# Two score banks and three projection banks in both 64-wide attentions, and the second attention's exponentials per head

## The chip, the cores and the metric

The kernel runs on one core of a Trainium2 chip. The core has five engines that run side by side, each through its own list of instructions in order: TensorE (PE in the profile, PEld for its weight loads) multiplies matrices into eight PSUM banks, VectorE (DVE), ScalarE (ACT) and GpSimd (POOL) work on tiles, and SyncE (SP) starts most DMA transfers. They wait for each other by semaphores alone. The metric is the device time of one execution in microseconds (us), lower is better.

## The reference, cut to what matters

A network of four layers, each an attention and a mixture of experts, over 8 sequences of 128 tokens with 128 features. The keys and values come from 8 contexts of 77 tokens. The change is in the attentions of the first two layers, which have 16 heads of 64:

```
layer 0:  Q, K, V = x Wq, c Wk, c Wv;  Q, K = rope(Q), rope(K)
          scores = (Q / 8) K^T, -1e9 where the mask is 0;  out = (softmax(scores) V) Wo
layer 1:  scores = (Q K^T) * 64^-0.5, no mask;  out = softmax(scores) V
          out = relu(out w_out1) w_out2, then a normalization with gamma
```

## The kernel before

Everything stays in SBUF; each layer's attention runs over the eight sequences (batches), software-pipelined in steps. `Attention` holds the order of one step as a list of slots, and `rounds` walks every engine through the same list, each engine doing its own share of a slot. A step has four ticks, one for each group of four heads. S are the scores of a group (TensorE, `L772`), X its exponentials (ScalarE, `L969` or `L974`), T the transposes of its probabilities (`L780`, copied to SBUF by ScalarE, `L979`), A the attended values (`L787`, copied by ScalarE, `L983`), F a projection for the next batch. In the second attention Z is the output projection (`L735`) with a ReLU copy on ScalarE and Y a second, small one; in the first Y is the output projection. The list, with the group number, and a prime where the slot still belongs to the batch before:

```
tick 0:  S0  N3'  q0  T2'  X0  k0  A1'
tick 1:  S1  N0   q1  T3'  X1  A2'
tick 2:  S2  N1   k1  T0   X2  A3'
tick 3:  S3  N2   Z' (second attention)  v0  T1  X3  v1  A0  Y'
```

VectorE does the soft-max's row work in the slot S: in it, it takes the scores out of the bank, finds their maximum, and inverts the sums and divides the exponentials (`L871`) of the group before. In the first attention it adds the mask's bias while it copies the scores to `sc` (`L885`), which frees the bank; ScalarE then takes four exponentials, one a head, each with the maximum as its bias and the row sum as accumulator output. In the second, VectorE takes the maximum from the bank (`L897`), subtracts it into `sc` (`L901`), which frees the bank, ScalarE takes one exponential of all four heads, and VectorE adds the rows up (`L863`).

Each slot has a PSUM bank by its kind: bank 0 for all S, 1 for T, 2 for A, 3 for Z and Y, and 4 to 7 for the projections F by their number modulo four. Before TensorE fills a bank it waits until the last user's reader has taken it. The projections are read by ScalarE (v, and q in the second attention) or by VectorE: in the first attention q and k go through two products with sine and cosine (`L847`), the second of which frees the bank, a shuffle (`L850`) and a sum on GpSimd (`L1016`, `L1025`); in the second attention VectorE copies k twice (`L857`). Ahead of the first step all engines run the projections k0 and k1 "of batch -1" (they hold keys of the first batch) and q0, k0, q1, k1, v0, v1 of batch 0.

The attention stages are written out in full, with no hardware loop; a step of the list serves the scores of batch s and the end of batch s - 1. The last two steps have few or no projections, and VectorE begins the next normalization in them.

Of the kernel before, what the change touches and what calls it, by code (L numbers as in the profile page):

```python
# [8 lines left out]
ALU = mybir.AluOpType  # L9
# [4 lines left out]
S = 128  # L14
D = 128
K = 77
# [33 lines left out]
class Attention:  # L50
# [5 lines left out]


    BANK = {"S": (0,), "T": (1,), "A": (2,), "R": (3,), "Z": (3,), "Y": (3,), "F": (4, 5, 6, 7)}
    PROJECTED = BANK["F"]

    def __init__(self, fills, dh, scale, masked, hidden, spread, start):
        self.fills, self.dh, self.scale, self.masked = fills, dh, scale, masked
        self.wide = dh == 64
        self.slots = []
        left = list(range(len(fills)))
        late = {}

        def due(kind, n, group, ticks, place):
            tick = group + ticks
            late.setdefault((tick % NG, place), []).append((kind, n, tick // NG))  # L70

        for g in range(NG):
            due("X", g, g, 0, 3)
            due("N", g, g, 1, 1)
            due("T", g, g, 2, 2)
            due("A", g, g, 3, 4)
        if hidden:
            due("Z", 0, 3, 4, 1)
        due("Y", 0, 3, 4, 5)
        for tick in range(NG):  # L80
            self.slots.append(("S", tick, 0))
            for place in range(1, 6):
                self.slots += late.get((tick, place), [])
                if place in (1, 3, 5):
                    n = (spread[tick] + (5 - place) // 2) // 3
                    self.slots += [("F", left.pop(0), -1) for _ in range(n)]
        assert not left and max(s[2] for s in self.slots) == 1
        self.start = list(start)
        self.ahead = [f for f, (kind, _) in enumerate(fills) if kind == "k"]
        self.first = [sum(self.bank(("F", f)) == k for f in self.ahead + list(range(len(fills)))) for k in range(8)]  # L90
        self.each = [sum(self.bank(s) == k for s in self.slots) for k in range(8)]
# [41 lines left out]
def build(nc, A, out):  # L133
    ctx = ExitStack()
    with ctx:
# [696 lines left out]
        def mha_vector(v, c, n):  # L832
# [25 lines left out]
                                      bank[p_, 0:4 * K].rearrange("p (n b t) -> p b n t", n=2, b=2)).then_inc(done, 1)  # L858


            def add_up(g, b):
                v.wait_ge(sem(f"probs{n}"), NG * b + (g + 1))
                v.tensor_reduce(total[:, g, :], pr[:, g, :, :], AX_X, ALU.add).then_inc(sem(f"sum{n}"), 1)  # L863

            def invert(g, b):
                v.wait_ge(sem(f"sum{n}" if n == 1 else f"probs{n}"), NG * b + (g + 1))
                v.reciprocal(rc[:, g, :], total[:, g, :]).then_inc(sem(f"inverse{n}"), 1)

            def divide(g, b):
# [4 lines left out]
            def work(kind, g, b, j):  # L874
                if kind == "S":
# [7 lines left out]
                    if m.masked:  # L883
                        bias = (bias0 if n == 0 else bias3)[:, bass.ds(b, 1), :].to_broadcast([S, G, K])
                        v.tensor_tensor(group, raw, bias, ALU.add).then_inc(taken[use[0]], 1)  # L885
                        raw = group
                    if m.masked:
                        if weights:
                            invert(*before)
                        after(v, use)  # L890
                        v.tensor_reduce(mx[:, g, :], raw, AX_X, ALU.max, negate=True).then_inc(sem(f"max{n}"), 1)  # L891
                        if weights:
                            divide(*before)
                        return
                    if weights:
                        add_up(*before)
                    v.tensor_reduce(mx[:, g, :], raw, AX_X, ALU.max).then_inc(sem(f"max{n}"), 1)  # L897
                    if weights:
                        invert(*before)
                    v.wait_ge(sem(f"max{n}"), NG * b + (g + 1))  # L900
                    v.tensor_tensor(group, raw, mx[:, g, :].unsqueeze(2).to_broadcast([S, G, K]), ALU.subtract)\  # L901
                     .then_inc(taken[use[0]], 1)
                    if weights:
                        divide(*before)
                elif kind == "N":
                    if (g, b) == (NG - 1, B - 1):
                        if n == 1:
                            add_up(g, b)
                        invert(g, b)
                        divide(g, b)  # L910
                elif kind != "X":
# [28 lines left out]
        def mha_scalar(a, n):  # L940
            m = attn[n]

            def project(b, j, f):
# [10 lines left out]
                if n == 1 and kind == "q":  # L954
                    bank = read(a, use)
                    nc.scalar.activation(qT[j][:, 4 * part:4 * part + 4, :], bank[:, :].rearrange("p (n t) -> p n t", n=4),
                                         ACT.Copy).then_inc(taken[use[0]], 1)
                if kind == "qk":
                    bank = read(a, use)
                    nc.scalar.activation(qT[j][:, 0, :], bank[:, 0:S], ACT.Identity, scale=m.scale).then_inc(sem("q_taken"), 1)  # L960
# [2 lines left out]
                    nc.scalar.activation(k3[:, :], bank[:, S:S + K], ACT.Copy).then_inc(taken[use[0]], 1)  # L963

            def work(kind, g, b, j):
                if kind == "X" and m.masked:
                    a.wait_ge(sem(f"max{n}"), NG * b + (g + 1))
                    for i in range(G):
                        last = nc.scalar.activation(pr[:, g, i, :], sc[:, g, i, :], ACT.Exp, bias=mx[:, g, i:i + 1],  # L969
                                                    accum_out=total[:, g, i:i + 1])  # L970
                    last.then_inc(sem(f"probs{n}"), 1)
                elif kind == "X":
                        after(a, m.use("S", g, b))
                        nc.scalar.activation(pr[:, g, :, :], sc[:, g, :, :], ACT.Exp, scale=m.scale).then_inc(sem(f"probs{n}"), 1)  # L974
                elif kind != "N":
                    use = m.use(kind, g, b)
                    if kind == "T":
# [855 lines left out]
```

## Time and profile before

| | us |
|---|---|
| median of three runs | 697.94 (697.85 to 698.07) |
| the profiled execution | 699.11 |
| its span, first to last instruction | 697.4 |
| first attention, first scores to the end of its full steps | 26.59 to 113.19 |
| second attention, first scores to the end of its full steps | 199.62 to 280.40 |
| busy: TensorE, VectorE, ScalarE, GpSimd | 592.8 (85%), 393.8 (56%), 327.0 (47%), 169.5 (24%) |

The busy shares are means over the whole span; the stages differ. The profile's views name an instruction by its line of the kernel, its output and inputs, and put idle time ahead of an instruction in brackets with what ended it.

### The profile page before, as it was taken

How to read it: one execution, taken by the hardware profiler on the slowest of the kernel's cores; microseconds unless marked ns; L12 is line 12 of the kernel's file. 1: busy time of each engine (PE TensorE's matmuls, PEld its weight loads, DVE VectorE, ACT ScalarE, POOL GpSimd, SP SyncE). 2: the span in 40 equal slices, each digit the busy share in tenths (PEclk: the TensorE clock that was granted, in tenths of full speed). 3: DMA queues.
4: the chain of work that ended last, by engine and by line, in shares of the span. 5: the costliest groups of instructions: out<-in, count | busy, mean ns of one | idle time of the engine just before them, and what ended most of it. 6: DMA issues, size and time to landing. Idle time of an engine off the chain costs nothing.

```text
span 697.4 us, 12844 instructions
## 1 busy us (share of the span) xinstructions
PE 592.8 (85%) x4255; PEld 496.4 (71%) x4255; DVE 393.8 (56%) x1289; ACT 327.0 (47%) x1042; POOL 169.5 (24%) x206
## 2 busy tenths in 40 slices
PE   5589999889879999986999887999997788875396
PEld 4457777669767877765998775999987455544395
DVE  4798888636666766685334656111124566686032
ACT  1267667830045554533443113444342799960274
POOL 6644344100030000113122103211201322234144
PEclk9999999989999999977999977999999799975599
DMA  7300000030099300000116000011000000001452
GB/s 225 82 1 1 3 1 1 1 121 30 16 204 234 74 1 1 1 1 0 32 41 211 28 1 0 32 31 60 31 16 0 1 1 1 1 1 38 129 188 80
DMA packets 33404, 33.55 MB, mean 48 GB/s; under 512 B 8128, under 2 KB 26940, under 8 KB 33349
## 3 DMA queue, kind: packets, MB, share of 16 engines
q1 hardware_dynamic: 31013, 29.17, 15.7%
q10 hardware_dynamic: 1472, 2.10, 1.0%
q0 software_dynamic: 864, 1.59, 0.7%
q8 instruction: 30, 0.49, 0.3%
q14 instruction: 25, 0.20, 0.1%
HBM read 22.54 MB, written 10.76 MB: 48 GB/s over the span
## 4 chain that ended last, share of the span: by engine, by line
PE 60%; DVE 19%; ACT 9%; POOL 4%; issue 3%; DMA 3%; SPq 0%; POOLq 0%; ACTq 0%; DVEq 0%
PE bank L1243 15%; PE bank L735 6%; ACT pr L969 5%; PE bank L772 4%; PE bank L710 4%; PE bank L1223 3%; PE bank L1224 3%; PE bank L1225 3%; PE bank L787 3%; DVE rope L847 3%; PE bank L780 3%; DVE rope L850 2%; DVE stats L515 2%; PE bank L718 2%; DVE pr L871 2%
## 5 line engine op out<-in xcount | busy, mean ns | idle before, releaser
L1401 DVE SCALAR_TENSOR_TENSOR x<-bank,r_cb,x 128x128 f32<-128x128 f32 x192 | 54.1, 344 | 115.8 <-PE bank L1243 115.4
L969 ACT ACTIVATE pr<-sc,mx 128x77 f32<-128x77 f32 x256 | 88.4, 349 | 24.6 <-DVE mx L891 24.6
L530 POOL TENSOR_TENSOR rstd<-ve,exponent 128x1 f32<-128x1 f32 (+1 forms) x50 | 32.3, 646 | 276.8 <-DVE ve L520 274.0
L979 ACT ACTIVATE pT<-bank 77x512 f32<-77x512 f32 x96 | 56.3, 586 | 34.5 <-PE bank L780 34.2
L780 PE MATMUL bank<-ident,pr 128*77 128x128 f32 x384 | 61.7, 286 | 5.8 <-DVE pr L871 5.6
L1310 ACT ACTIVATE hT<-bank,spare 128x512 f32<-128x512 f32 x64 | 42.5, 691 | 49.5 <-PE bank L1225 49.5
L1243 PEld LDWEIGHTS bank<-we,hT 128*128 128x128 f32 x512 | 61.6, 197 | 1.9 <-DMA we<-in_L_experts 0.6
L780 PEld LDWEIGHTS bank<-ident,pr 128*77 128x77 f32 x384 | 47.7, 155 | 21.2 <-issue 17.5
L1243 PE MATMUL bank<-we,hT 128*128 128x128 f32 x512 | 61.9, 280 | 0.4 <-DMA we<-in_L_experts 0.4
L1243 PEld LDWEIGHTS bank<-spare,hT 128*128 128x128 f32 x512 | 59.5, 192 | 1.2
L1243 PE MATMUL bank<-spare,hT 128*128 128x128 f32 x512 | 59.5, 275 | 0.0
L871 DVE TENSOR_TENSOR pr<-pr,rc 128x308 f32<-128x308 f32 x96 | 52.3, 545 | 0.1
L637 ACT ACTIVATE xnT<-bank 128x512 f32<-128x512 f32 x16 | 9.5, 595 | 88.8 <-PE bank L629 88.8
L969 ACT ACTIVATION_READ_ACCUMULATOR pr<-sc,mx 128x1 f32 x256 | 48.3, 189 | 0.0
L787 PE MATMUL bank<-pT,va 77*64 77x128 f32 x512 | 43.0, 290 | 3.4 <-ACT oT L983 3.4
L787 PEld LDWEIGHTS bank<-pT,va 77*64 77x64 f32 x512 | 27.2, 138 | 23.4 <-issue 12.8
L1223 PE MATMUL bank<-tokens_high,w_high 128*128 128x512 f32 x96 | 41.9, 436 | 0.0
L885 DVE TENSOR_TENSOR sc<-bank,bias 128x308 f32<-128x308 f32 x64 | 30.1, 470 | 17.2 <-PE bank L775 11.7
L1224 PE MATMUL bank<-tokens_low,w_high 128*128 128x512 f32 x96 | 39.2, 408 | 0.0
L1225 PE MATMUL bank<-tokens_high,w_low 128*128 128x512 f32 x96 | 39.1, 408 | 0.0
L718 PE MATMUL bank<-xnT,wide_weights 128*128 128x128 f32 x256 | 36.6, 290 | 0.0
L1310 ACT ACTIVATE hT<-bank,we 128x512 f32<-128x512 f32 x32 | 21.4, 689 | 30.5 <-PE bank L1225 30.4
(262 smaller groups left out, 1215.8 us busy)
## 6 DMA issues: line engine op xcount, KB each, us to landing
sent<-far SPq DMA_DIRECT2D x1, 8514.0 KB, 40.3
spare<-in_L_experts SPq DMA_DIRECT2D x16, 256.0 KB, 2.8
hT<-in_L_experts SPq DMA_DIRECT2D x15, 256.0 KB, 2.9
we<-in_L_experts SPq DMA_DIRECT2D x24, 128.0 KB, 2.1
wide_weights<-in_L_experts SPq DMA_DIRECT2D x1, 2048.0 KB, 10.3
pairs<-sent SPq DMA_DIRECT2D x8, 129.0 KB, 3.1
wide_weights<-in_L_xattn_w_kv ACTq DMA_DIRECT2D x2, 512.0 KB, 6.1
qT<-sent SPq DMA_DIRECT2D x6, 129.0 KB, 2.5
```

The costliest lines, as they stand in the source:

```text
L718: last = nc.tensor.matmul(bank[:, i * S:(i + 1) * S], w[f"L{n}{kind}"][:, o:o + 128], xnT[:, b, :], start=True, stop=True)
L780: last = nc.tensor.transpose(bank[0:K, i * S:(i + 1) * S], pr[:, g, i, :], ident[:, :])
L787: last = nc.tensor.matmul(bank[p_, i // 2 * S:(i // 2 + 1) * S], va[j][:, h * 64:(h + 1) * 64], pT[g][:, i, :], start=True, stop=True)
L871: v.tensor_tensor(pr[:, g, :, :], pr[:, g, :, :], rc[:, g, :].unsqueeze(2).to_broadcast([S, G, K]), ALU.mult)\
L969: last = nc.scalar.activation(pr[:, g, i, :], sc[:, g, i, :], ACT.Exp, bias=mx[:, g, i:i + 1], accum_out=total[:, g, i:i + 1])
L979: nc.scalar.activation(pT[g][:, :, :], bank[0:K, :].rearrange("p (h t) -> p h t", h=G), ACT.Copy)\
L1223: nc.tensor.matmul(bank[:, :], w1_high[j][:, block], tokens_high[:, half, :], start=True, stop=False)
L1224: nc.tensor.matmul(bank[:, :], w1_high[j][:, block], tokens_low[:, half, :], start=False, stop=False)
L1225: last = nc.tensor.matmul(bank[:, :], w1_low[j][:, block], tokens_high[:, half, :], start=False, stop=True)
L1243: last = nc.tensor.matmul(bank[:, t * D:(t + 1) * D], h[:, nb, t * S:(t + 1) * S], we[n][j][:, offset + nb * D:offset + (nb + 1) * D], sta ...
L1310: nc.scalar.activation(hT[q % 2][:, nb, :], bank[:, :], func, bias=we[n][j][:, at:at + 1])\
L1401: last = v.scalar_tensor_tensor(x[:, tile, :], bank[:, t * D:(t + 1) * D], s3["cb"][:, tile, bass.ds(2 * i + j, 1)], x[:, tile, :], ALU.mu ...
```

## The change

For both attentions with heads of 64, the scores of even groups go to bank 0 and of odd groups to bank 4, and the projections have banks 5, 6 and 7. In the second attention the subtraction and the row sums leave VectorE: it takes the negated maximum from the bank, and ScalarE takes four exponentials, one a head, straight from the score bank, with that maximum as bias and the row sums as accumulator output; the last of them frees the bank. The factor 64^-0.5 moves into ScalarE's copy of q.

```
@@ -56,11 +56,13 @@
 
 
     BANK = {"S": (0,), "T": (1,), "A": (2,), "R": (3,), "Z": (3,), "Y": (3,), "F": (4, 5, 6, 7)}
-    PROJECTED = BANK["F"]
 
     def __init__(self, fills, dh, scale, masked, hidden, spread, start):
         self.fills, self.dh, self.scale, self.masked = fills, dh, scale, masked
         self.wide = dh == 64
+        if self.wide:
+            self.BANK = dict(self.BANK, S=(0, 4), F=(5, 6, 7))
+        self.PROJECTED = self.BANK["F"]
         self.slots = []
         left = list(range(len(fills)))
         late = {}
@@ -858,12 +860,11 @@
                                       bank[p_, 0:4 * K].rearrange("p (n b t) -> p b n t", n=2, b=2)).then_inc(done, 1)
 
 
-            def add_up(g, b):
-                v.wait_ge(sem(f"probs{n}"), NG * b + (g + 1))
-                v.tensor_reduce(total[:, g, :], pr[:, g, :, :], AX_X, ALU.add).then_inc(sem(f"sum{n}"), 1)
-
             def invert(g, b):
-                v.wait_ge(sem(f"sum{n}" if n == 1 else f"probs{n}"), NG * b + (g + 1))
+                if m.masked:
+                    v.wait_ge(sem(f"probs{n}"), NG * b + (g + 1))
+                else:
+                    after(v, m.use("S", g, b))
                 v.reciprocal(rc[:, g, :], total[:, g, :]).then_inc(sem(f"inverse{n}"), 1)
 
             def divide(g, b):
@@ -884,28 +885,15 @@
                         bias = (bias0 if n == 0 else bias3)[:, bass.ds(b, 1), :].to_broadcast([S, G, K])
                         v.tensor_tensor(group, raw, bias, ALU.add).then_inc(taken[use[0]], 1)
                         raw = group
-                    if m.masked:
-                        if weights:
-                            invert(*before)
-                        after(v, use)
-                        v.tensor_reduce(mx[:, g, :], raw, AX_X, ALU.max, negate=True).then_inc(sem(f"max{n}"), 1)
-                        if weights:
-                            divide(*before)
-                        return
-                    if weights:
-                        add_up(*before)
-                    v.tensor_reduce(mx[:, g, :], raw, AX_X, ALU.max).then_inc(sem(f"max{n}"), 1)
                     if weights:
                         invert(*before)
-                    v.wait_ge(sem(f"max{n}"), NG * b + (g + 1))
-                    v.tensor_tensor(group, raw, mx[:, g, :].unsqueeze(2).to_broadcast([S, G, K]), ALU.subtract)\
-                     .then_inc(taken[use[0]], 1)
+                    if m.masked:
+                        after(v, use)
+                    v.tensor_reduce(mx[:, g, :], raw, AX_X, ALU.max, negate=True).then_inc(sem(f"max{n}"), 1)
                     if weights:
                         divide(*before)
                 elif kind == "N":
                     if (g, b) == (NG - 1, B - 1):
-                        if n == 1:
-                            add_up(g, b)
                         invert(g, b)
                         divide(g, b)
                 elif kind != "X":
@@ -954,7 +942,7 @@
                 if n == 1 and kind == "q":
                     bank = read(a, use)
                     nc.scalar.activation(qT[j][:, 4 * part:4 * part + 4, :], bank[:, :].rearrange("p (n t) -> p n t", n=4),
-                                         ACT.Copy).then_inc(taken[use[0]], 1)
+                                         ACT.Identity, scale=m.scale).then_inc(taken[use[0]], 1)
                 if kind == "qk":
                     bank = read(a, use)
                     nc.scalar.activation(qT[j][:, 0, :], bank[:, 0:S], ACT.Identity, scale=m.scale).then_inc(sem("q_taken"), 1)
@@ -963,15 +951,14 @@
                     nc.scalar.activation(k3[:, :], bank[:, S:S + K], ACT.Copy).then_inc(taken[use[0]], 1)
 
             def work(kind, g, b, j):
-                if kind == "X" and m.masked:
+                if kind == "X":
+                    use = m.use("S", g, b)
+                    scores = sc[:, g, :, :] if m.masked else P[use[0]][:, 0:G * K].rearrange("p (h k) -> p h k", h=G)
                     a.wait_ge(sem(f"max{n}"), NG * b + (g + 1))
                     for i in range(G):
-                        last = nc.scalar.activation(pr[:, g, i, :], sc[:, g, i, :], ACT.Exp, bias=mx[:, g, i:i + 1],
+                        last = nc.scalar.activation(pr[:, g, i, :], scores[:, i, :], ACT.Exp, bias=mx[:, g, i:i + 1],
                                                     accum_out=total[:, g, i:i + 1])
-                    last.then_inc(sem(f"probs{n}"), 1)
-                elif kind == "X":
-                        after(a, m.use("S", g, b))
-                        nc.scalar.activation(pr[:, g, :, :], sc[:, g, :, :], ACT.Exp, scale=m.scale).then_inc(sem(f"probs{n}"), 1)
+                    last.then_inc(sem(f"probs{n}") if m.masked else taken[use[0]], 1)
                 elif kind != "N":
                     use = m.use(kind, g, b)
                     if kind == "T":
```

## Rows read from the trace of the kernel before

**Rows 1.** Windows: length, busy PE, PEld, DVE, ACT, POOL, granted clock, DMA.
```profile
41.20:113.19 71.99, 67.88 (x540) 53.58 (x541) 62.06 (x164) 50.61 (x214) 30.95 (x30) 1.00 0.01 1
...
210.98:280.40 69.42, 69.00 (x552) 55.34 (x551) 46.33 (x124) 36.72 (x87) 0.00 (x0) 1.00 0.34 71
```

**Rows 2.** Waits of VectorE, 41.20 to 113.19 us: total, times, longest.
```profile
DVE x L918 <- PE bank L735: 6.9, 4, 1.7
```

**Rows 3.** Timeline of a first-attention step: start, duration, engine, operation [idle before, releaser].
```profile
93.40 0.79 PE L772 MATMUL bank<-pairs,qT 128*128 128x154 f32 x4 [0.51 <-DVE sc L885]
...
93.77 0.98 DVE L871 TENSOR_TENSOR pr<-pr,rc 128x308 f32<-128x308 f32 x1
...
94.03 1.02 PE L710 MATMUL bank<-wide_weights,cxT 128*77 128x512 f32 x2
...
94.86 0.43 PEld L780 LDWEIGHTS bank<-ident,pr 128*77 128x77 f32 x4 [0.69 <-issue]
94.89 0.63 PE L780 MATMUL bank<-ident,pr 128*77 128x128 f32 x4
```

**Rows 4.** Timeline ahead of the first attention's first step.
```profile
13.21 1.91 PE L718 MATMUL bank<-xnT,wide_weights 128*128 128x128 f32 x8
...
16.84 0.47 DVE L847 SCALAR_TENSOR_TENSOR rope<-bank,cos 128x308 f32<-128x308 f32 x1
...
17.62 0.68 DVE L847 SCALAR_TENSOR_TENSOR rope<-bank,sin 128x512 f32<-128x512 f32 x1
...
19.80 1.29 POOL L1016 TENSOR_TENSOR qT<-rope 128x512 f32<-128x512 f32 x1 [0.17 <-POOL pairs L1025]
...
26.59 1.12 PE L772 MATMUL bank<-pairs,qT 128*128 128x154 f32 x4 [4.48 <-POOL pairs L1025]
```

**Rows 5.** Timeline ahead of the second attention's first step.
```profile
192.25 1.92 PE L718 MATMUL bank<-xnT,wide_weights 128*128 128x128 f32 x8
...
194.38 3.01 DVE L857 COPY pairs<-bank 64x308 f32<-64x308 f32 x6
...
199.62 0.69 PE L772 MATMUL bank<-pairs,qT 128*128 128x154 f32 x4
```

**Rows 6.** Windows of two short stretches, columns as in rows 1.
```profile
34.00:38.00 4.00, 2.50 (x14) 1.38 (x12) 4.00 (x10) 2.62 (x13) 2.23 (x2) 1.00 0.00 0
...
192.20:194.20 2.00, 1.96 (x9) 1.67 (x8) 1.17 (x5) 0.00 (x0) 1.80 (x7) 0.53 0.00 0
```

**Rows 7.** Timeline of the second attention's first step, its third scores.
```profile
205.26 0.79 PE L772 MATMUL bank<-pairs,qT 128*128 128x154 f32 x4 [2.12 <-DVE sc L901]
```

**Rows 8.** Groups of ScalarE by form (busy us, mean ns), and two timeline rows.
```profile
L969 ACT ACTIVATE pr<-sc,mx 128x77 f32<-128x77 f32 x256 | 88.4, 349 | 24.6 <-DVE mx L891 24.6
...
L974 ACT ACTIVATE pr<-sc 128x308 f32<-128x308 f32 x32 | 14.5, 454 | 5.9 <-DVE sc L901 5.8
...
L1741 ACT ACTIVATE cxT<-bank 128x77 f32<-128x77 f32 x8 | 1.1, 233 | 0.0
...
82.46 0.36 ACT L969 ACTIVATE pr<-sc,mx 128x77 f32<-128x77 f32 x1 [0.25 <-DVE mx L891]
...
83.85 0.57 ACT L949 ACTIVATE va<-bank 77x512 f32<-77x512 f32 x1
```

**Rows 9.** Timeline of a second-attention step, from its third transposes to the output projection.
```profile
231.80 0.60 PE L780 MATMUL bank<-ident,pr 128*77 128x128 f32 x4
...
232.93 0.45 ACT L974 ACTIVATE pr<-sc 128x308 f32<-128x308 f32 x1
...
233.28 0.37 ACT L983 ACTIVATE oT<-bank 128x256 f32<-128x256 f32 x1
...
233.79 2.02 PE L735 MATMUL bank<-oT,wide_weights 128*128 128x128 f32 x16
```

**Rows 10.** Waits of TensorE, 280.40 to 318.00 us.
```profile
PE bank L772 <- DVE sc L901: 4.4, 3, 2.3
```

**Rows 11.** Timeline of the second attention's sixth step, its output projection.
```profile
289.72 3.63 PE L735 MATMUL bank<-oT,wide_weights 128*128 128x128 f32 x16
```

## The prediction

> **What bounds the kernel now.** I read the windows by stage first, then the timelines of one step of each attention, then the waits. The windows [rows 1] show two different stages. In the first attention five steps take 71.99 us, 14.40 each; TensorE is busy 67.88 of them, VectorE 62.06. In the second, 69.42 us hold five steps, 13.88 each, and TensorE is busy 69.00: that stage is TensorE's.
>
> In the first attention a chain holds both engines. VectorE waits there mainly for the output projection at a step's end, 1.7 us a time [rows 2]; from the step's first scores on it works nearly without a pause. The reader is to see one spot [rows 3]: the fourth scores start at 93.40 after TensorE waited 0.51 us for VectorE to empty the one score bank. That is the wait which the second bank takes away. But what TensorE does after the v projection (94.03) is the transposes, and their weights, loaded at 94.86, are the probabilities that VectorE divides from 93.77 to 94.75. The load follows 0.11 us later whether or not the scores came early. Without that wait TensorE would be free at 94.89, too: two arms of one VectorE chain that end together.
>
> **First attention, steady steps.** The second score bank lets the fourth scores start about 0.5 us sooner; the stall moves to the transposes, late by as much, and v1, the attended block, the output projection and the next scores stay where they are. VectorE's work and order do not change, and its chain still starts at the step's first scores. I put 0.0 a step. Bounds: nothing, or, if the transposes were not held, all of TensorE's idle time, (71.99 - 67.88) / 5 = 0.82 us a step. Three projection banks instead of four cost nothing inside the steps: each bank is asked for again three projections later, when its reader is done by some 3 us; that distance is the cover.
>
> **First attention, ahead of the first step.** Here the cover is gone. Ahead of the loop the order is k0 and k1 of the batch before, then q0, k0, q1, k1, v0, v1. With banks 5, 6, 7 by number modulo three, the early k1 and q0 are both in bank 5 and next to each other. Now q0 has a bank of its own and runs at 13.21 [rows 4]. After, it waits until VectorE's second product of k1 has read the bank, 16.84 + 0.47 = 17.31. Behind it in TensorE's queue stand all later projections and the first scores; VectorE's q0 products wait for it, and GpSimd's sums for those. q0's eight rows took 1.91 us, as long as the 1.92 in a stretch with a granted clock of 0.53, so at the lower level [rows 5, 6]; after, TensorE would have idled for four microseconds ahead of them. 17.31 + 0.06 + 1.91 + 0.04 = 19.32 against 17.62 for VectorE's first q0 product: 1.70 late. GpSimd, which goes from sum to sum until the first scores at 26.59, has 0.1 to spare. Cost +1.6; with q0 at the full clock, half of 1.91, +0.65.
>
> **Second attention, ahead of the first step.** The same clash: q0 stands at 192.25 [rows 5] and would wait for both copies of the early k1. VectorE comes to them late, after a normalization; six copies take 3.01 us from 194.38, so the fourth ends at 194.38 + 4 x 0.50 = 196.39. q0 starts 4.2 us later. From there to the first scores TensorE's own work is, with 0.86 us for a 512-column projection at the full clock (94.03 to 94.89 [rows 3]) and twice that at the lower: q0 1.72 and k0 1.03 low, q1 1.2 across the rise, k1 0.52, v0 and v1 0.86 each, the transposes of xn 0.43; 6.6 us in all. First scores at 203.1 against 199.62: +3.45. At the full clock throughout it is 4.9 us, and +1.7.
>
> **Second attention, the first step.** TensorE waits 2.12 us for the single score bank [rows 7]. With two, the third scores wait for the first exponentials instead, since ScalarE now frees the bank, after longer work. I walk it as 0.95 shorter; bounds 0 and -2.1.
>
> **Second attention, five full steps.** The sum and the subtraction leave VectorE, which is not the bound there: nothing. ScalarE gets four exponentials with accumulation for one. Price [rows 8]: one of 308 columns takes 0.454 us and holds the engine 0.35 (232.93 to 233.28 [rows 9]); the first attention's four of 77 take 0.349 each and, with their accumulator reads, hold it from 82.46 to 83.85, 1.39. That is +1.04 a group, the upper bound. The lower: 0.22 each, of which 0.13 for a plain copy out of a bank (0.233 less overlap) and 0.09 for the read, +0.53. The source is a bank, but all else is the first attention's instruction, so I take a value near it, +0.90.
>
> Three of the four groups hide this: ScalarE idles half of a step (36.72 of 69.42 busy [rows 1]). The third does not. The chain [rows 9]: transposes at 231.80, their copy on ScalarE, the third exponentials at 232.93, the copy of the last attended block at 233.28, and the output projection at 233.79, which starts 0.14 after that copy ends, TensorE idle ahead of it. The longer exponentials go in at full length: 5 x 0.90 = +4.5 (2.65 to 5.2).
>
> The Trainium skill's page "ScalarE: Activation LUTs" (section "What ACT_TABLE_LOAD costs") speaks against this part: a bias by pointer costs 280 ns and 0.833 ns an element, an immediate 186, and neighbours overlap by 93. By it one of 308 takes 443 ns and one of 77 with a pointer 344, which this trace bears out (454 and 349); four hold the engine 1.00 us, +0.65 a group, and the sum below would give 703.1. The accumulator reads, which the trace shows, are not in it.
>
> **Second attention, the last steps.** There VectorE normalizes as well and is the bound; TensorE waits for its subtraction three times, 4.4 us together [rows 10]. Without sum and subtraction, and with two banks, these waits shrink, and the exponentials' length comes in their place. I take half: -2.2 (bounds 0 and -4.4).
>
> **The sum.** 1.6 + 3.45 - 0.95 + 4.5 - 2.2 = +6.4 us; what lies behind the second attention only moves. The profiled execution took 699.11 us (span 697.4 and 1.7 around it), 1.2 above the median of 697.94. It becomes 705.5, the median 704.3.
>
> **The rivals.**
> 1. TensorE runs ahead in the first attention. If the division did not hold the transposes, seven steps could gain 0.82 each, -5.7: 698.6, not slower by what can be told. For it: the 0.51 wait, one a step. Against it: the 0.11 us between division and load [rows 3]. It decides from 0.7 us a step on.
> 2. The clock falls in the second attention's steps, where TensorE gets a pause of 1.2 us ahead of the output projection. At 289.72 that projection took 3.63 us against 2.02 [rows 9, 11]. Five times 1.6 is +8: 712.3. Against it: a stretch with TensorE busy 2.50 of 4 us kept a granted clock of 1.00 [rows 6].
> 3. The clock is high at both delayed projections: -0.95 and -1.75, 701.6. Against it: the 1.91 and 1.92 us, before a still longer pause.
> 4. The second attention's end gains all of its 4.4 us and its first step 2.1: 700.9.
>
> **Chances.** Forecast 0.60, rivals 0.13, 0.07, 0.13 and 0.07. The terms' bounds give the forecast alone 700.5 to 708. Reaching towards rivals 1 and 2 until no more than 2 in 10 is left out: 699.5 to 709. A measurement of this kernel tells about 0.2%, 1.4 us. Slower by more: the forecast, rivals 2 to 4 and a little of 1, 0.80; within it most of rival 1, 0.11; faster, rival 1 with a good end, 0.09.
>
> **What would show it.** Right: q0's matmuls near 17.4 us, and 4 us later than now in the second attention, released by VectorE; the first attention's first scores near 28.2; its steps still 14.4, with a 0.5 us stall at the transposes and none at the scores; steps of 14.8 in the second, the output projection released by ScalarE's copy; a group of four exponentials from the bank near 1.25 us; fewer waits in the last steps. Wrong: steps under 14.0 in the first attention, or near 13.9 in the second, or a q0 without a wait.

## The result and the profile after

The change makes the kernel slower. Its four runs have a median of 710.71 us (709.09 to 712.84) against 698.01 before, a ratio of 1.0146 with a 95% interval of 1.0104 to 1.0187. Taken once more, the ratio was 1.0154 (1.0112 to 1.0195): 709.76 against 700.56 us. Forecast were 704.3 us and 699.5 to 709.0: the direction and most of the mechanism hold, the size was 6 us short, and the median lies 1.7 us above the range.

The windows of the same five steps of each attention, of the changed kernel, answer to [rows 1]:

```profile
43.18:115.17 71.99, 68.23 (x540) 53.52 (x541) 62.10 (x164) 50.49 (x214) 30.96 (x30) 1.00 0.01 1
215.39:289.03 73.64, 68.96 (x552) 55.24 (x551) 29.95 (x84) 52.92 (x229) 0.00 (x0) 1.00 0.27 57
```

The first attention's steps are as long as they were, with VectorE as busy. The second attention's five steps have grown by more than 4 us, while TensorE is busy for as long as before: the growth is all waiting. VectorE has lost a third of its work there and ScalarE has gained 16 us.

The timeline of the changed kernel ahead of the first attention, and one of its steps (to [rows 3, 4]):

```profile
16.82 0.47 DVE L849 SCALAR_TENSOR_TENSOR rope<-bank,cos 128x308 f32<-128x308 f32 x1
...
17.35 2.08 PE L720 MATMUL bank<-xnT,wide_weights 128*128 128x128 f32 x8 [4.24 <-DVE rope L849]
...
28.33 1.36 PE L774 MATMUL bank<-pairs,qT 128*128 128x154 f32 x4 [2.60 <-POOL pairs L1012]
...
53.73 0.63 PE L782 MATMUL bank<-ident,pr 128*77 128x128 f32 x4 [0.43 <-DVE pr L872]
```

q0 now waits 4.24 us for VectorE's second product of the early k1, and the first scores stand 1.74 us later. The last line is from a step: there the stall has gone from the scores to the transposes, released by VectorE's division.

The timeline ahead of the second attention and in its first step (to [rows 5, 7]):

```profile
195.69 2.00 DVE L859 COPY pairs<-bank 64x308 f32<-64x308 f32 x4
...
197.74 2.07 PE L720 MATMUL bank<-xnT,wide_weights 128*128 128x128 f32 x8 [4.89 <-DVE pairs L859]
199.60 1.23 PE L726 MATMUL bank<-cxT,wide_weights 128*128 128x154 f32 x4
...
204.86 0.69 PE L774 MATMUL bank<-pairs,qT 128*128 128x154 f32 x4
...
209.77 0.79 PE L774 MATMUL bank<-pairs,qT 128*128 128x154 f32 x4 [1.39 <-ACT pr L959]
```

q0 (197.74) waits for the copies of the early keys, k0 (199.60) follows, and the first scores stand 5.24 us later than before. The third scores now wait for ScalarE's exponentials, 1.39 us instead of 2.12.

The timeline of a full step, from the third transposes to the output projection, and the projection of the sixth step (to [rows 9, 11]):

```profile
237.07 0.60 PE L782 MATMUL bank<-ident,pr 128*77 128x128 f32 x4
...
237.71 0.59 ACT L966 ACTIVATE pT<-bank 77x512 f32<-77x512 f32 x1
...
238.21 0.31 ACT L959 ACTIVATE pr<-bank,mx 128x77 f32<-128x77 f32 x1
238.41 0.20 ACT L959 ACTIVATION_READ_ACCUMULATOR pr<-bank,mx 128x1 f32 x1
...
239.41 0.38 ACT L970 ACTIVATE oT<-bank 128x256 f32<-128x256 f32 x1
...
239.93 2.02 PE L737 MATMUL bank<-oT,wide_weights 128*128 128x128 f32 x16 [0.94 <-ACT oT L970]
...
298.31 2.02 PE L737 MATMUL bank<-oT,wide_weights 128*128 128x128 f32 x16 [0.93 <-ACT oT L970]
```

Four exponentials hold ScalarE from 238.21 to 239.41, 1.20 us where the one held it 0.35, and the copy of the attended block starts behind them; TensorE waits 0.94 us for it at every output projection. The groups of ScalarE by form (busy us, mean ns), to [rows 8]:

```profile
L959 ACT ACTIVATE pr<-sc,mx 128x77 f32<-128x77 f32 x256 | 88.5, 348 | 22.9 <-DVE mx L892 22.9
...
L959 ACT ACTIVATE pr<-bank,mx 128x77 f32<-128x77 f32 x128 | 39.3, 322 | 3.1 <-DVE mx L892 3.0
```

The waits of TensorE in the last steps, 284.1 to 333 us (to [rows 10]):

```profile
PE bank L737 <- ACT oT L970: 1.9, 2, 0.9
PE bank L789 <- ACT oT L970: 1.7, 3, 0.7
PE bank L782 <- DVE pr L872: 1.3, 1, 1.3
```

The 4.4 us at the scores are gone, and waits of 4.9 us have come at other places.

Every kernel here has the same 4255 matmuls in the same order, so that the starts of the same matmul in TensorE's timeline can be set side by side. The table does that for the profiled execution of each; the experiments follow below. The turn of xn is TensorE's transposition of the normalized tokens, and the router's products are the first matmuls of the mixture of experts behind it. Columns: start of the first attention's first scores; from the turn of xn behind the first mixture of experts to the second attention's first scores; from these to the next step's first scores; one full step; from the fifth output projection to the router's products; start of these; from them to the last matmul (us).

```
kernel               scores  ahead  first   step   last   router   behind
before                26.59  12.28  11.36  13.86  51.02   326.40   365.41
before, again         26.59  13.66  11.36  13.86  49.91   327.75   366.26
changed               28.33  16.22  10.54  14.73  48.94   333.05   372.51
changed, again        28.35  16.40  10.54  14.73  49.05   333.25   368.06
banks alone           28.89  16.47  10.10  13.86  51.06   331.77   366.60
exponentials alone    26.57  12.28  18.68  17.59  55.18   355.67   368.82
early key             26.57  14.88  10.54  14.73  50.30   330.64   367.93
exponentials late     28.33  16.18  10.54  13.63  46.00   323.22   367.65
early key and late    26.58  14.97  10.54  13.63  46.74   320.87   363.90
banks, early key      26.58  14.85  10.09  13.86  49.12   324.58   366.68
hold of 4 us          26.58  12.28  11.36  13.86  54.93   330.36   367.28
hold of 7.6 us        26.57  12.28  11.36  13.86  58.58   333.97   364.81
```

Up to the router's products the changed kernel is 6.65 us late, where the sum of the forecast was 6.4; against the second profile of the kernel before it is 5.30. Another 7.10 us of the first profile (372.51 - 365.41) came behind them, in code that no kernel here changes.

### The profile page after: what moved, and what is told of

It reads as the page before. It is cut to its first block, busy times and chain, and to the rows that moved or that the text cites. A ratio compares the mean times of both kernels' runs of the same rounds, so it can differ in the third digit from the quotient of the medians.

```text
span 711.1 us, 13035 instructions
## 1 busy us (share of the span) xinstructions
PE 596.0 (84%) x4255; PEld 497.2 (70%) x4255; DVE 369.3 (52%) x1225; ACT 353.1 (50%) x1266; POOL 169.0 (24%) x206
## 4 chain that ended last, share of the span: by engine, by line
PE 58%; DVE 19%; ACT 11%; issue 4%; POOL 3%; DMA 3%; SPq 1%; POOLq 0%; ACTq 0%; DVEq 0%
PE bank L1230 15%; PE bank L737 6%; ACT pr L959 6%; PE bank L1210 3%; PE bank L782 3%; PE bank L1211 3%; PE bank L1212 3%; DVE rope L849 3%; DVE pr L872 3%; PE bank L712 3%; PE bank L774 3%; PE bank L789 3%; PE bank L720 3%; DVE rope L852 2%; ACT pT L966 2%
## 5 line engine op out<-in xcount | busy, mean ns | idle before, releaser
L782 PE MATMUL bank<-ident,pr 128*77 128x128 f32 x384 | 62.2, 287 | 13.9 <-DVE pr L872 13.7
L872 DVE TENSOR_TENSOR pr<-pr,rc 128x308 f32<-128x308 f32 x96 | 54.3, 566 | 0.1
L720 PEld LDWEIGHTS bank<-xnT,wide_weights 128*128 128x128 f32 x256 | 35.4, 211 | 9.9 <-DVE pairs L859 5.3
L959 ACT ACTIVATE pr<-bank,mx 128x77 f32<-128x77 f32 x128 | 39.3, 322 | 3.1 <-DVE mx L892 3.0
```

Of the source, the lines that this page charges most:

```text
L720: last = nc.tensor.matmul(bank[:, i * S:(i + 1) * S], w[f"L{n}{kind}"][:, o:o + 128], xnT[:, b, :], start=True, stop=True)
L782: last = nc.tensor.transpose(bank[0:K, i * S:(i + 1) * S], pr[:, g, i, :], ident[:, :])
L872: v.tensor_tensor(pr[:, g, :, :], pr[:, g, :, :], rc[:, g, :].unsqueeze(2).to_broadcast([S, G, K]), ALU.mult)\
L959: last = nc.scalar.activation(pr[:, g, i, :], scores[:, i, :], ACT.Exp, bias=mx[:, g, i:i + 1], accum_out=total[:, g, i:i + 1])
```

## The experiments

**The two halves alone.** First the banks without the exponentials, then the exponentials without the banks.

```diff
 # banks alone: before.py with
+        if self.wide:
+            self.BANK = dict(self.BANK, S=(0, 4), F=(5, 6, 7))
...
```

> The kernel before with the banks of the changed one (two for scores, three for projections), and the second attention's subtraction, sums and single exponential left as they were. Theory (the three projection banks cost ahead of each attention, the exponentials cost in the steps): the first scores stand at 28.3 us as in the changed kernel, the second attention's first scores about 5 us behind the kernel before, its steps near the old 13.87 us, and the second attention ends 2 to 6 us behind the kernel before (332 at most, against 333.05 changed). Rival (three projection banks are what stretches the second attention's steps): the steps stay at 14.7 us and the end near 336. For what lies behind: if its time is set by where lower-clock stretches fall and not by the exponentials, it lies between 371 and 378 us here too.

Measured: 703.43 us, 1.0041 of the kernel before (1.0009 to 1.0073). The first scores are late by as much as in the changed kernel (by 0.56 us more, but its first matmul also started later, at 8.82 us against 7.26), the part ahead of the second attention is the changed kernel's, 16.47 us (its scores stand 6.59 us behind the kernel before, where I expected about 5), and the steps are the old ones. What lies behind takes 372.1 us from the router's products to the end of the span (703.9 - 331.77), within the 371 to 378 that I gave, but near the kernel before's 371.0 and not the changed kernel's 378.1. So the banks cost ahead of both attentions and nothing in the steps; the rival falls. Their own gain is in the first step, 11.36 to 10.10.

```diff
 # exponentials alone: the changed kernel without
-        if self.wide:
-            self.BANK = dict(self.BANK, S=(0, 4), F=(5, 6, 7))
```

> The changed kernel with the old banks: one for scores, four for projections; the second attention's exponentials per head from the one score bank, which they now hold for longer. Theory: nothing is lost ahead of either attention (first scores at 26.6 and at 199.6 to 200 us, as in the kernel before), the steps of the second attention are at least the changed kernel's 14.7 us, up to 15.6, since the next scores must also wait for four exponentials, and it ends 3 to 9 us behind the kernel before. Rival (the step's cost comes from the three projection banks): steps near 13.9 us and an end within 1 us of the kernel before.

Measured: 730.47 us, 1.0405 (1.0357 to 1.0453). Nothing is lost ahead of either attention, as expected. But a step takes 17.59 us, 2 us above the upper end that I gave, and the second attention ends 29 us late instead of 3 to 9. The waits of TensorE in five steps of this kernel, 217.74 to 305.67 us, say why:

```profile
PE bank L772 <- ACT pr L957: 17.4, 15, 1.4
```

3.5 us a step at the scores: with one bank the next scores stand behind four exponentials, three times in a step, and these stand behind whatever ScalarE has ahead of them. The upper end that I gave, 15.6, has room for one such wait a step beside the 14.73. The second score bank is what makes exponentials from a bank bearable: together the halves cost 0.87 a step.

**Undo the clash in bank 5.** The early keys' second product, ahead of the loop, goes to the second score bank, which is free there.

```diff
 # early key: the changed kernel with
+        self.early = {f: self.bank(("F", f)) for f in self.ahead}
+        if self.wide:
+            self.early[3] = 4
...
+            if step < -1:
+                bank = self.early[n]
...
```

> The changed kernel, but the early keys' second product, ahead of both wide attentions, goes to the second score bank, so that the first queries' bank is free. Theory (the clash in bank 5 costs 1.7 us ahead of the first attention and 3.9 us ahead of the second): first scores back at 26.6 to 26.8 us, the first attention ends near 143.4, the second attention's first scores stand near 200 us, its steps stay at 14.7 us, and it ends near 327.5 (changed 333.05). Rival (the clash only shows a wait that another thing, the key's rope or a lower clock, sets anyway): the first scores stay later than 28 and 203 us. If the rest takes as long as in the changed kernel the whole is near 705 us; if it falls back to the old 371 us, near 699.

Measured: 703.22 us, 1.0035 (1.0006 to 1.0063). Ahead of the first attention the theory is exact: first scores at 26.57. Ahead of the second it got 1.34 us back (16.22 to 14.88) where 3.9 were expected, though the clash is gone, and so the router's products stand at 330.64 and not near 327.5. The timeline of this kernel:

```profile
189.35 1.05 PE L727 MATMUL bank<-xnT,wide_weights 128*128 128x128 f32 x8
...
193.23 2.00 DVE L866 COPY pairs<-bank 64x308 f32<-64x308 f32 x4
...
194.27 1.40 PE L733 MATMUL bank<-cxT,wide_weights 128*128 128x154 f32 x4 [3.86 <-DVE pairs L866]
...
195.46 1.92 PE L727 MATMUL bank<-xnT,wide_weights 128*128 128x128 f32 x8
...
201.06 0.69 PE L781 MATMUL bank<-pairs,qT 128*128 128x154 f32 x4
```

q0 now runs at once, in 1.05 us, and then TensorE waits 3.86 us for the copies of the early keys all the same, since k0 is to follow into the bank of the early k0. VectorE starts these copies 7.05 us behind the turn of xn (193.23 - 186.18), as in the kernel before (194.38 - 187.33). What differs is behind them: q1 takes 1.92 us here. The timeline of the kernel before shows its early keys, which wait 2.03 us for VectorE, then k0, and the same q1 at the full clock:

```profile
190.37 2.09 PE L724 MATMUL bank<-cxT,wide_weights 128*128 128x154 f32 x8 [2.03 <-DVE x L1401]
...
195.42 0.79 PE L724 MATMUL bank<-cxT,wide_weights 128*128 128x154 f32 x4 [1.25 <-DVE pairs L857]
196.05 1.05 PE L718 MATMUL bank<-xnT,wide_weights 128*128 128x128 f32 x8
```

From the first copy to the first scores it is 7.83 us here and 5.24 before. The windows of the part ahead, of the kernel before and of this one, carry the granted clock in the third column from the end, 0.86 against 0.77:

```profile
187.33:199.62 12.29, 9.00 (x45) 7.13 (x46) 9.33 (x33) 2.63 (x5) 6.30 (x17) 0.86 0.44 114
```

```profile
186.18:201.06 14.88, 9.97 (x45) 7.70 (x46) 9.32 (x33) 2.62 (x5) 6.28 (x17) 0.77 0.55 136
```

So the 2.6 us that stay are projections at the lower of the two clock levels: from k0 to the first scores it is 6.79 us here and 4.20 before. That does not make the rest, 1.3 us, the price of the clash. In the changed kernel q0 starts 9.10 us behind the turn of xn, 1.01 later than k0 does in the kernel before (8.09); q0 itself, moved behind the wait, takes 1.86 up to k0; and from k0 to the first scores it is 5.26 us, 1.06 longer than before. Undoing the clash gives back the first two, 2.87 us, and loses 1.53 of it again to slower projections behind k0 (6.79 against 5.26).

The early keys come sooner in this kernel than before, q0 runs right behind them at the full clock, and TensorE idles longer ahead of k0. The profiles in which q0 runs ahead of the copies line up by that idle time: 1.22 to 1.51 us go with 12.28 us for the whole part (four profiles with the old banks), 2.03 with 13.66 (the kernel before, again), 3.86 to 3.99 with 14.85 to 14.97 (the three with the early key). No run changes the idle time alone.

**Break the chain at the output projection.** On ScalarE the exponentials of a group stand behind the attention copy of the same tick.

```diff
 # exponentials late: the changed kernel with
-            due("X", g, g, 0, 3)
+            due("X", g, g, 0, 3 if masked else 5)
```

> The changed kernel, but on ScalarE the second attention's exponentials of a group stand behind the attention copy of the same tick and not ahead of it. Theory (the output projection waits for the copy of the last group's attention, which waits behind four exponentials): the wait of 0.94 us at the output projection goes, the steps fall from 14.73 to 13.9 to 14.1 us, and the second attention ends near 329 to 330 us instead of 333.05. Rival 1 (ScalarE's whole load, or the chain of scores, maximum, exponentials and division, sets the step): it stays within 0.2 us of 14.7 with the wait moved to the transposes or the scores. Rival 2 (later exponentials hold the score banks): the steps get longer than 14.9.

Measured: 698.04 us, 0.9967 of the kernel before (0.9944 to 0.9990). The timeline of the same place in this kernel:

```profile
248.83 0.59 ACT L966 ACTIVATE pT<-bank 77x512 f32<-77x512 f32 x1
...
249.43 0.38 ACT L970 ACTIVATE oT<-bank 128x256 f32<-128x256 f32 x1
249.71 0.32 ACT L959 ACTIVATE pr<-bank,mx 128x77 f32<-128x77 f32 x1
...
249.96 2.02 PE L737 MATMUL bank<-oT,wide_weights 128*128 128x128 f32 x16
```

The projection follows without a wait. The window of five steps of this kernel:

```profile
213.97:282.24 68.27, 68.27 (x552) 55.35 (x551) 29.86 (x84) 55.77 (x227) 0.00 (x0) 1.00 0.29 61
```

TensorE is busy for all of it: 13.63 us a step, 0.3 better than the best that I expected and below the kernel before. The last steps gain too, 46.00 us against 48.94, and the router's products stand at 323.22, 6 us ahead of the 329 to 330 that I gave. With the new exponentials, one place in a list decides between a loss of 0.87 us a step and a gain of 0.23. Both rivals fall.

**Both mends.**

> The changed kernel with both mends: the early keys' second product in the second score bank, and the second attention's exponentials behind the attention copy. Theory (the two costs stand apart and add up): first scores at 26.6 to 27 us, steps of the second attention at 13.65 us with TensorE busy throughout, the second attention ends 3 to 5 us ahead of the kernel before (321.5 to 323.5), and the whole comes 3 to 9 us under the kernel before on the same chip. Rival (the exponentials' place had already taken all that can be had, and the wait ahead of the second attention is VectorE's copy of the early keys, not the bank): an end near 323.5 as with the exponentials late alone, and the same whole time as that one.

Measured: 692.73 us, 0.9911 of the kernel before (0.9875 to 0.9947): faster than both kernels, by 7.8 us against the one before. The two costs add up: the mends alone put the router's products 2.41 and 9.83 us ahead of the changed kernel's 333.05, and both together put them at 320.87, 12.18 ahead. That is 5.5 us ahead of the kernel before, half a microsecond more than my range. The rest of the gain beyond that is behind them, 363.90 us, the shortest of all, and is not counted on.

**The banks with the early key, old exponentials.**

> The kernel before with the two score banks and three projection banks and with the early keys' second product in the second score bank; the second attention's exponentials as they were. Theory (the banks cost only ahead of the attentions): first scores at 26.6 to 27 us, steps of the second attention at the old 13.87 us, and an end of the second attention within 1.5 us of the kernel before. Second point: the clock ahead of the second attention's first scores. If the early key alone settles that part, those scores stand at 199.6 to 200.5 us; if a stretch at the lower clock comes again while TensorE waits for VectorE's copy of the keys, near 201.5.

Measured: 699.00 us, 0.9986 (0.9958 to 1.0015). First scores at 26.58 us, the old step, and again 14.85 us ahead of the second attention, the low-clock case: those scores stand at 200.97. The second attention ends 1.82 us ahead of the kernel before, 0.3 more than I had allowed. Banks without a clash are worth nothing that can be measured, so the gain of both mends doesn't come from them alone; with them it took the new exponentials and their place behind the copy. Whether the old single exponential, put behind the copy, would gain as well was not tried.

**Both kernels once more.**

> The changed kernel itself, run and profiled once more beside the kernel before. Theory (up to the end of the second attention the time is set by the code; behind it the code is the old one and its time goes by where stretches at the lower clock fall, which differs from execution to execution): the second attention ends again 6 to 7.5 us behind the kernel before, with steps of 14.73 us, while from the router's products behind it to the last matmul there are 365 to 370 us, not the 372.5 of the first profile. Rival (the change itself makes the later part longer): 371.5 us or more again, and a whole 13 us over the kernel before on the same chip.

Measured: 709.76 us. Up to the router's products the changed kernel repeats (333.25 us against 333.05), behind them it takes 368.06 us and not 372.51: the theory, within its numbers. The full 7.10 us are not a property of the change. Nor is the 6.85 at the router's products a fixed number: against the profile of the kernel before that follows it is 5.50.

> The kernel before, profiled once more. Theory: the part behind the second attention, whose code no kernel here changes, takes 365 to 370 us and not the same as in the first profile (365.4), with low-clock stretches in other places; the steps of both attentions repeat within 0.05 us. Rival (its time is fixed for a given kernel): 365.4 us within 0.5 us.

Measured: 701.28 us, and 366.26 us behind the router's products. That is within the theory's numbers and 0.85 us from the first profile, where the rival allowed 0.5. Both attentions' steps repeat; the part ahead of the second attention does not (13.66 against 12.28 us, at a granted clock of 0.75 against 0.86). In these runs the kernel before ranged from 695.93 to 702.95 us over 17 executions.

**A hold, and nothing of the change.** Two kernels in which ScalarE copies the turned tokens several times more, behind the second attention.

```diff
 # in turn_scalar of before.py; 6 times for the first, 12 for the second
+            if (st, c_) == ("f1", 1):
+                for i in range(6):
+                    nc.scalar.activation(dst[:, 4:8, :], tiles, ACT.Copy).then_inc(sem("held"), 1)
+                    a.wait_ge(sem("held"), i + 1)
```

> The kernel before with a hold and nothing else: behind the second attention, ScalarE copies the second half of the turned tokens six times more, one after the other, ahead of the copy that the router and the expert products wait for (about 3.7 us). Theory (the part behind the second attention has no fixed length: a shift moves its lower-clock stretches to other places): from the router's products to the last matmul it takes between 364 and 370 us, not 365.4 exactly, and the whole is 2 to 6 us over the kernel before. Rival (what lies behind only moves): the whole is 3.7 us over the kernel before, within 0.7.

> The kernel before with a hold of twelve such copies (about 7.4 us), so that the part behind the second attention starts about as late as in the changed kernel, with none of the change in it. Theory: if that lateness alone makes the part behind it longer, as the changed kernel's 9 us between the medians against 6.7 us at the end of the second attention suggests, the whole is 9 to 11 us over the kernel before and the part from the router's products on takes 367 us or more. Rival 1 (what lies behind only moves): 7.4 us over, within 0.8, and 365 to 366.5 us. Rival 2 (its length is chance, from execution to execution): the profile shows anything from 364 to 372 us and the medians differ by 7.4 us, with the same spread as the kernel before.

Measured: the holds put the router's products at 330.36 and 333.97 us, 3.96 and 7.57 later. The first kernel takes 706.48 us, 6.46 over the kernel before (1.0102, 1.0063 to 1.0140), the second 707.36, 7.34 over (1.0117, 1.0083 to 1.0150). So a hold of 4 us costs more than itself, half a microsecond beyond the 2 to 6 of my theory, and one of 7.6 us just itself, with 364.81 us behind it. For the longer hold my theory that lateness alone makes the rest longer gave 9 to 11 us and 367 us or more, and both were missed, though that hold starts the part as late as the changed kernel does. It is not excluded: the interval of the 7.34 runs from 5.8 to 10.5 us. That the rest only moves is not borne out for the shorter hold; its interval begins at 4.4 us (0.0063 of 700.02), above the 3.96. That the length is chance from execution to execution (rival 2) fits the longer hold.

## Why the prediction was right, and where it failed

Term by term, from the first profiles (forecast, measured): ahead of the first attention +1.6, +1.74; its steady steps 0.0, 0.0 (14.40 and 14.40); ahead of the second +3.45, +3.94; the first step -0.95, -0.82; five full steps +4.5, +4.31 (68.72 us against 64.41 from the second step's scores to the fifth output projection); the last steps -2.2, -2.08. The rest of the first attention (+0.29) and the first mixture of experts (-0.72) differ by as much between the two profiles of the kernel before (+0.27 and +0.82). Together that is +6.65, but for rounding, against +6.4. How near that is owes something to the profile that it is measured from: against the second profile of the kernel before the term ahead of the second attention is +2.56, the last steps -0.97, and the sum 5.30.

- **The first attention.** The two arms of one VectorE chain were read rightly: the second bank moved the stall to the transposes and gained nothing. The rival in which TensorE runs ahead did not come.
- **The clash of early k1 and q0.** Shown in both places, by the wait rows and by its undoing. Ahead of the second attention the forecast walked the delay rightly, with q0 and k0 at the lower clock level in it: q0 4.2 us later (behind the turn of xn, 9.10 against 4.92), and 6.6 us from there to the first scores, where 7.12 were measured. What was wrong came behind the prediction, in the expectation for the early key: I called the whole delay the clash, and undoing the clash gave back only 1.34 us of it, since the projections behind it then ran slower.
- **The exponentials on the chain.** Shown by putting them behind the copy. The value of 0.90 a group, near the first attention's four, was 0.85 (1.20 - 0.35). By the page "ScalarE: Activation LUTs" of the Trainium skill (section "What ACT_TABLE_LOAD costs") one of 77 elements with a pointer as bias is an estimated 344 ns, and four of them, overlapping, an estimated 1.00 us. The trace has 322 ns from a bank, but a hold of 1.20 us with the accumulator reads in it, so the group's price by that page alone was too low.
- **The last steps.** The number came out, -2.08 for -2.2, but not as it was reasoned: half of the 4.4 us at the scores was to be saved, and instead all of them went and waits of 4.9 us came in their place. The windows of the last steps, first of the kernel before; then of the kernel before again, with the timeline of its sixth output projection; then of the changed kernel:

```profile
275.38:326.40 51.02, 40.68 (x284) 32.42 (x284) 35.60 (x125) 20.16 (x46) 10.12 (x17) 0.84 0.00 1
```

```profile
277.84:327.75 49.91, 39.09 (x285) 30.81 (x285) 35.61 (x125) 20.13 (x46) 10.08 (x17) 0.88 0.00 1
```

```profile
292.18 2.02 PE L735 MATMUL bank<-oT,wide_weights 128*128 128x128 f32 x16
```

```profile
284.11:333.05 48.94, 39.74 (x284) 31.18 (x284) 27.16 (x104) 27.21 (x109) 10.08 (x17) 0.85 0.00 1
```

Against the first profile TensorE's idle time falls by 1.14 us and its busy time by 0.94. Against the second the idle time falls by 1.62, but TensorE is busy 0.65 longer, at a lower granted clock, and the gain is 0.97. The sixth projection, 3.63 us in the first profile [rows 11], took 2.02 in the second. So up to half of the 2.08 is the clock's, and the hit was partly luck.
- **The clock rival.** The wait ahead of the output projection did not lower the clock: the window of the five steps has 1.00, and the sixth projection took 2.02 us, not 3.63. The latter tells little, since it took 2.02 in the kernel before again as well.

The step that failed is "what lies behind the second attention only moves". It was put at nothing and was +7.10 us in the first profile and +2.65 in the second (368.06 - 365.41), or +6.25 and +1.80 against the second profile of the kernel before. By the medians it shows too: the second comparison has the changed kernel 9.2 us late with an interval of 7.8 to 13.7 (0.0112 and 0.0195 of 700.56), above the 6.85 at its router's products. The range stopped short of this also because it allowed 1.4 us for what a measurement can tell, from three runs that lay within 0.22 us; the 17 later executions of the kernel before spread over 7 us. The windows of two stretches there, the third and the fourth layer's attention, show where; of the kernel before:

```profile
389.45:416.28 26.83, 21.62 (x127) 19.99 (x127) 13.46 (x50) 4.28 (x9) 1.02 (x1) 0.75 0.00 1
542.03:581.19 39.16, 32.01 (x244) 21.92 (x245) 23.49 (x67) 35.06 (x165) 10.06 (x4) 0.91 0.00 1
```

Of the changed kernel, the same matmuls:

```profile
395.03:423.57 28.54, 23.33 (x126) 21.85 (x126) 13.60 (x50) 4.28 (x9) 1.02 (x1) 0.71 0.00 1
549.54:593.47 43.93, 36.64 (x244) 24.76 (x245) 25.35 (x67) 35.61 (x165) 9.70 (x4) 0.80 0.00 1
```

And of the changed kernel, again:

```profile
395.28:423.82 28.54, 23.33 (x126) 21.85 (x126) 13.61 (x50) 4.28 (x9) 1.02 (x1) 0.71 0.00 1
549.81:590.12 40.31, 33.75 (x245) 22.82 (x245) 23.47 (x67) 35.38 (x165) 10.06 (x4) 0.87 0.00 1
```

The other engines' busy time is the same within 8%; TensorE is busy longer at a lower granted clock. In the third layer's attention both profiles of the changed kernel lose 1.71 us, in the fourth's 4.77 and 1.15. With 6.85 us up to the router's products and 2.65 behind them, the second profile is 9.50 late, near the 9.2 between the medians of its runs (7.30 against the second profile of the kernel before).

What stays open is why these stretches come out so. Chance alone is a poor account: the third layer's attention takes 28.54 us in both profiles of the changed kernel, 28.55 with the early key and 28.04 with the banks and the early key; it takes 26.57 to 26.83 in both profiles of the kernel before, with either half alone, with the exponentials late and with both holds, and 25.05 with both mends. Lateness alone does not lengthen this stretch, since both holds have 26.83; for the whole part the holds leave it open. What in the work ahead of a stretch decides its clock, these runs don't tell.

## What to carry to other kernels

When a longer operation goes onto an engine that idles half of the time, look at what stands behind it in that engine's list and who waits for that: here the same exponentials cost 0.87 us a step ahead of a copy and gained 0.23 behind it. When a ring of buffers gets shorter, look at the order ahead of the loop as well as in it, since two uses that are far apart in the loop can be neighbours there. And where the clock is granted by stretches, don't take it that code behind a shift of a few microseconds keeps its length: leave room for it in the range, here 364 to 373 us for one and the same code.

## What was not expected of the hardware

- An exponential of 128x77 with a bias by pointer took 322 ns from a PSUM bank and 348 from SBUF in the same profile, and four with their accumulator reads held ScalarE 1.20 us against 1.39 [rows 8].
- Up to the router's products the timing of TensorE can repeat closely: the kernel with the long hold stands within 0.03 us of the kernel before at the second attention's end (turn of xn at 320.54 against 320.51 us). It need not: in the second profile of the kernel before that turn stands at 321.86. Behind the router's products one and the same code took 363.90 to 372.51 us in twelve profiles.
- In the changed kernel TensorE kept a granted clock of 1.00 through steps with a wait of 0.94 us each. Ahead of the second attention of the early-key kernel, where it had idled 3.86 us, the projections that followed ran at the lower level (1.92 us for eight matmuls that take 1.05 at the higher).
